# Second layer of a two-layer attention and FFN program: attention steps in pairs, projection matmuls dealt out by eighths of a unit

### What does this kernel compute?

```python
    # --- layer 0 (recurrent) ---
    ...
    # --- layer 1 (recurrent) ---   x: (16, 2048, 1024)
    xn = _layernorm(x, axis=-1)
    s = _L1_attn_ref(xn, ...)       # causal softmax(q k^T / 8) v per head, then @ Wo.T + bo
    g = _silu(_L1_ffn_ref(xn, L1_ffn_weight))   # xn @ sign(weight).T
    x = x + s * g
    return x
```

### Which lines change?

The attention goes in double steps d of two steps: S, S, then O, O of the double step before, then the projection matmuls. At the first O of a pass the matmuls stand ahead of the two O instead. The units are no longer placed whole: the matmuls of a block's units and halves are dealt out evenly over its double steps, by single matmuls (`PARTS`), so that a unit can begin in one double step and end in another; `FILLS[d]` names the units that end in d, which is where the other engines handle them. There are four `PT` buffers instead of three. Output halves of block Q stand in block Q + 3 instead of Q + 2, with 24 halves in the last block instead of 16. ScalarE takes two exponentials and then `rinv_act`; VectorE takes two masks, then `on_dve`, then the evacuations.

```diff
--- before.py
+++ after.py
@@ -122,31 +122,38 @@
     return out
 
 
+ND = NT1
+OUT_OF = {3: (0,), 4: (1,), 5: (2,), 6: (3,), 7: (4, 5, 6)}
+
+
 def fill_order():
 
 
-
-    fills = {t: [] for t in range(2 * NT1)}
-    for C in range(1, 9):
-        units = [("u", C, u) for u in range(26)] if C < 8 else []
-        halves = [("o", j, h) for P in ((C - 3,) if C < 8 else (5, 6)) if P >= 0
-                  for j in range(4 * P, 4 * P + 4) for h in range(2)]
-        items, t0, n = spread(units, halves), T0[C - 1], T0[C] - T0[C - 1]
-        n //= NPR
-        for p in range(NPR):
-            a, b = len(items) * p // NPR, len(items) * (p + 1) // NPR
-            for i, x in enumerate(items[a:b]):
-                at = 1 if i < 2 else 1 + (i - 1) * (n - 1) // (b - a - 1)
-                fills[t0 + n * p + at].append(x)
-        if C < 8:
-            fills[T0[C] - 1] += [("u", C, u) for u in range(26, NU)]
-    return fills
-
-
-FILLS = fill_order()
+    parts, whole = {d: [] for d in range(ND)}, {d: [] for d in range(ND)}
+    for P in range(8):
+        units = [("u", P + 1, u) for u in range(26)] if P < 7 else []
+        halves = [("o", j, h) for Q in OUT_OF.get(P, ()) for j in range(4 * Q, 4 * Q + 4)
+                  for h in range(2)]
+        items, d0, n = spread(units, halves), T0[P] // 2, (T0[P + 1] - T0[P]) // 2
+        for d in range(n):
+            a, b = EC * len(items) * d // n, EC * len(items) * (d + 1) // n
+            while a < b:
+                x, c = items[a // EC], min(b, EC * (a // EC + 1))
+                parts[d0 + d].append((x, a % EC, c - EC * (a // EC)))
+                if c % EC == 0:
+                    whole[d0 + d].append(x)
+                a = c
+        if P < 7:
+            rest = [("u", P + 1, u) for u in range(26, NU)]
+            parts[d0 + n - 1] += [(x, 0, EC) for x in rest]
+            whole[d0 + n - 1] += rest
+    return parts, whole
+
+
+PARTS, FILLS = fill_order()
 
 FIRST_UNITS = [(0, u) for u in range(NU)]
-FILL_LIST = [("u", C, u) for C, u in FIRST_UNITS] + [x for t in range(2 * NT1) for x in FILLS[t]] + [
+FILL_LIST = [("u", C, u) for C, u in FIRST_UNITS] + [x for d in range(ND) for x in FILLS[d]] + [
     ("o", j, h) for j in range(28, 32) for h in range(2)]
 FILL_NO = {x: n for n, x in enumerate(FILL_LIST)}
 
@@ -341,7 +348,7 @@
 
     qt = [m(512) for _ in range(4)]
     kt, vt = m(2 * S), m(2 * S)
-    PT = [m(1024) for _ in range(3)]
+    PT = [m(1024) for _ in range(4)]
     rinv = [m(1024).bitcast(F32) for _ in range(2)]
     opair = [m(512), m(512)]
 
@@ -1600,38 +1607,40 @@
         else:
             e.wait_ge(o_ev, 2 * a + b + 1)
 
-    def u_pe(e, C, u):
+    def u_pe(e, C, u, a=0, b=EC):
         n, ps = NU * C + u, bank("u", C, u)
-        if u == 0:
-            e.wait_ge(c_in[C % 2], slot(C))
-        if n == 0:
-            e.wait_ge(g_ev, NSUB * NT)
-        if C == 0 and u in (0, 8, 16, 26):
-            e.wait_ge(l1_in[(0, 8, 16, 26).index(u)], 16)
-        bank_free_pe(e, "u", C, u)
+        if a == 0:
+            if u == 0:
+                e.wait_ge(c_in[C % 2], slot(C))
+            if n == 0:
+                e.wait_ge(g_ev, NSUB * NT)
+            if C == 0 and u in (0, 8, 16, 26):
+                e.wait_ge(l1_in[(0, 8, 16, 26).index(u)], 16)
+            bank_free_pe(e, "u", C, u)
+            if u in (24, 25):
+                e.wait_ge(u_sqd, n_sqd(C, u))
+            if u == 34:
+                e.wait_ge(b_out, C + 1)
         xT = c_xT[C % 2]
-        if u < 16:
-            W, oc = (Wq, Wk)[u // 8], u % 8
-            for ec in range(EC):
+        if u == 34:
+            mm = e.matmul(ps[:, 0:8], ones8, b_dg, start=True, stop=True)
+        for ec in range(a, b) if u < 34 else ():
+            first, last = ec == 0, ec == EC - 1
+            if u < 16:
+                W, oc = (Wq, Wk)[u // 8], u % 8
                 mm = e.matmul(grp(ps, 128), W[:, D * ec + 128 * oc:D * ec + 128 * oc + 128],
-                              grp(xT, D)[:, :, 128 * ec:128 * ec + 128], start=(ec == 0),
-                              stop=(ec == EC - 1))
-        elif u in (24, 25):
-            e.wait_ge(u_sqd, n_sqd(C, u))
-            for oc in range(EC):
-                mm = e.matmul(ps[0:8, :], bsel[:, 8 * oc:8 * oc + 8], u_sqk[u - 24][oc],
-                              start=(oc == 0), stop=(oc == EC - 1))
-        elif u == 34:
-            e.wait_ge(b_out, C + 1)
-            mm = e.matmul(ps[:, 0:8], ones8, b_dg, start=True, stop=True)
-        else:
-            W, i = (Wv, u - 16) if u < 24 else (Wf, u - 26)
-            t, half = i // 2, i % 2
-            for ec in range(EC):
+                              grp(xT, D)[:, :, 128 * ec:128 * ec + 128], start=first, stop=last)
+            elif u in (24, 25):
+                mm = e.matmul(ps[0:8, :], bsel[:, 8 * ec:8 * ec + 8], u_sqk[u - 24][ec],
+                              start=first, stop=last)
+            else:
+                W, i = (Wv, u - 16) if u < 24 else (Wf, u - 26)
+                t, half = i // 2, i % 2
                 mm = e.matmul(ps, xT[:, D * t + 128 * ec:D * t + 128 * ec + 128],
                               W[:, D * ec + 512 * half:D * ec + 512 * half + 512],
-                              start=(ec == 0), stop=(ec == EC - 1))
-        mm.then_inc(u_ps, 1)
+                              start=first, stop=last)
+        if b == EC:
+            mm.then_inc(u_ps, 1)
 
     def u_dve(e, C, u):
         n, ps = NU * C + u, bank("u", C, u)
@@ -1793,7 +1802,7 @@
             for h in range(2):
                 W = ones64 if i else vt[:, b0 + 128 * jb + 64 * h:b0 + 128 * jb + 64 * h + 64]
                 mm = e.matmul(ps_o[i][64 * h:64 * h + 64, 512 - w:512], W,
-                              PT[t % 3][:, 512 * h:512 * h + w], start=first, stop=last)
+                              PT[t % 4][:, 512 * h:512 * h + w], start=first, stop=last)
         mm.then_inc(h_O, 1)
 
     def E_act(e, t):
@@ -1802,14 +1811,14 @@
         if t == T0[C]:
             e.wait_ge(*evac(NU * C + 34))
         e.wait_ge(h_S, t + 1)
-        if t >= 3:
-            e.wait_ge(h_O, t - 2)
-        e.activation(grp(PT[t % 3], 512)[:, :, 0:w], grp(ps_s[t % 2], 512)[:, :, 0:w], AF.Exp,
+        if t >= 4:
+            e.wait_ge(h_O, t - 3)
+        e.activation(grp(PT[t % 4], 512)[:, :, 0:w], grp(ps_s[t % 2], 512)[:, :, 0:w], AF.Exp,
                      bias=b_sh[:, 8 * C + p:8 * C + p + 1], scale=0.125).then_inc(h_E, 1)
 
     def mask_dve(e, t):
         if ATT[t][7]:
-            pv = grp(PT[t % 3], 512)[:, :, 0:128]
+            pv = grp(PT[t % 4], 512)[:, :, 0:128]
             e.wait_ge(h_E, t + 1)
             e.tensor_tensor(pv, pv, tri01.unsqueeze(1).broadcast_to((128, 2, 128)),
                             ALU.mult).then_inc(h_D, 1)
@@ -1863,17 +1872,19 @@
         e.dma_start(out=o_x1[z], in_=x1_d[128 * j:128 * j + 128, :]).then_inc(o_xin[z], 16)
         e.dma_start(out=o_g1[z], in_=g1_d[128 * j:128 * j + 128, :]).then_inc(o_gin[z], 16)
 
-    def o_pe(e, j, half):
-        if half == 0:
-            e.wait_ge(o_in[j % 2], slot(j))
-        if j == 0 and half == 0:
-            e.wait_ge(l1_in[4], 16)
-        bank_free_pe(e, "o", j, half)
-        for oc in range(EC):
+    def o_pe(e, j, half, a=0, b=EC):
+        if a == 0:
+            if half == 0:
+                e.wait_ge(o_in[j % 2], slot(j))
+            if j == 0 and half == 0:
+                e.wait_ge(l1_in[4], 16)
+            bank_free_pe(e, "o", j, half)
+        for oc in range(a, b):
             mm = e.matmul(bank("o", j, half), ot[j % 2][:, 128 * oc:128 * oc + 128],
                           Wo[:, D * oc + 512 * half:D * oc + 512 * half + 512],
                           start=(oc == 0), stop=(oc == EC - 1))
-        mm.then_inc(o_ps, 1)
+        if b == EC:
+            mm.then_inc(o_ps, 1)
 
     def o_dve(e, j, half):
         cs = slice(512 * half, 512 * half + 512)
@@ -1901,8 +1912,9 @@
         elif b == 0 and a + 1 < 28:
             o_sp(e, a + 1)
 
-    def fill_pe(e, kind, a, b):
-        (u_pe if kind == "u" else o_pe)(e, a, b)
+    def fill_pe(e, d):
+        for (kind, x, y), a, b in PARTS[d]:
+            (u_pe if kind == "u" else o_pe)(e, x, y, a, b)
 
     def fill_dve(e, kind, a, b):
         (proj_dve if kind == "u" else o_dve)(e, a, b)
@@ -1933,14 +1945,14 @@
             proj_sp(e, C, u)
         for x in LOADS[-1]:
             visit_sp(e, *x)
-        for t in range(2 * NT1):
-            if t == T0[2]:
+        for d in range(ND):
+            if 2 * d == T0[3]:
                 o_sp(e, 0)
-            bl, v, first = ATT[t][0], ATT[t][1], ATT[t][10]
+            bl, v, first = ATT[2 * d][0], ATT[2 * d][1], ATT[2 * d][10]
             if first:
                 for x in LOADS.get(4 * NPR * bl + v, ()):
                     visit_sp(e, *x)
-            for x in FILLS[t]:
+            for x in FILLS[d]:
                 fill_sp(e, *x)
         for j in range(28, NT):
             o_sp(e, j)
```

(50 more changed lines are left out.)

### Where does the old version spend its time?

The page is one execution under the profiler, slowest core; times in us unless marked ns, Lnnn a source line. Parts: engine busy times, 40 slices in busy tenths (PEclk is TensorE's granted clock), DMA queues, the critical chain, the costliest instruction groups (busy, mean ns, idle before and its releaser), DMA issues.

```text
span 3268.7 us, 49708 instructions; the slowest of 8 cores (3254.1 to 3268.7 us)
## 1 busy us (share of the span) xinstructions
PE 2747.1 (84%) x15566; PEld 1232.5 (38%) x15566; DVE 2077.6 (64%) x3157; ACT 1859.4 (57%) x2468; POOL 300.2 (9%) x512
## 2 busy tenths in 40 slices
PE   3366655678677999999999998799999999999996
PEld 2233333333333444444444444333333333333332
DVE  7899999965564787777887888443342326434233
ACT  5677777765454244444444444346676773567794
POOL 0000011110010000000000000121111112111100
PEclk9977777789888999999999999899999999999998
DMA  7433354443765112212212122645455436745564
GB/s 235 139 110 121 112 172 163 151 134 113 265 235 204 42 53 77 75 56 75 73 61 75 57 76 92 218 126 141 134 126 157 119 95 194 189 134 133 140 180 146
DMA packets 321764, 424.87 MB, mean 130 GB/s; under 512 B 215132, under 2 KB 225372, under 8 KB 319334
## 3 DMA queue, kind: packets, MB, share of 16 engines
q1 hardware_dynamic: 278310, 276.43, 30.1%
q0 software_dynamic: 43200, 145.26, 12.5%
HBM read 276.39 MB, written 145.23 MB: 129 GB/s over the span
## 4 chain that ended last, share of the span: by engine, by line
PE 60%; issue 17%; DVE 11%; ACT 6%; DMA 5%; DVEq 0%; SPq 0%; ACTq 0%; POOL 0%; POOLq 0%
PE ps_o L1795 9%; PE ps_u L1397 8%; PE ps_o L1404 8%; PE ps_s L1419 7%; PE ps_u L1616 6%; PE ps_u L1631 6%; PE ps_s L1777 6%; DVE mem L436 3%; PE ps_u L1873 3%; PE ps_s L1246 2%; PE ps_s L534 2%; DMA s_tm<-mem 2%; DMA mem<-x_in 1%; DVE mem L434 1%; ACT mem L1807 1%
## 5 line engine op out<-in xcount | busy, mean ns | idle before, releaser
L1807 ACT ACTIVATE mem<-ps_s,front_small 128x1024 bf16<-128x1024 f32 (+3 forms) x640 | 591.8, 991 | 283.8 <-PE ps_s L1777 281.9
L534 PE MATMUL ps_s<-identb_sb,mem 128*128 128x128 bf16 x2016 | 184.6, 249 | 235.5 <-ACT mem L564 103.4
L1397 PE MATMUL ps_u<-mem 128*128 128x512 bf16 (+1 forms) x1536 | 337.8, 363 | 4.6 <-DMA mem<-xqT 4.6
L1419 PE MATMUL ps_s<-mem 128*128 128x512 bf16 x1408 | 339.5, 384 | 0.0
L1404 PE MATMUL ps_o<-mem 128*128 128x512 bf16 (+1 forms) x1536 | 336.4, 362 | 0.0
L1493 ACT ACTIVATE mem<-ps_u 128x512 f32<-128x512 f32 x192 | 107.8, 562 | 380.8 <-PE ps_u L1397 239.0
L534 PEld LDWEIGHTS ps_s<-identb_sb,mem 128*128 128x128 bf16 x2016 | 153.6, 112 | 287.0 <-issue 266.7
L1531 DVE TENSOR_TENSOR mem<-mem,ps_o 128x512 f32<-128x512 f32 x192 | 123.1, 641 | 208.3 <-PE ps_o L1404 124.3
L1616 PE MATMUL ps_u<-mem 128*128 128x512 bf16 x1024 | 243.3, 385 | 12.6 <-DVE mem L1643 12.5
L1795 PE MATMUL ps_o<-mem 128*64 128x512 bf16 (+3 forms) x1280 | 239.6, 370 | 14.9 <-DVE mem L1837 6.9
L1631 PE MATMUL ps_u<-mem 128*128 128x512 bf16 x1024 | 232.5, 380 | 9.0 <-ACT mem L1677 8.5
(11 more groups left out here) (184 smaller groups left out, 3963.4 us busy)
## 6 DMA issues: line engine op xcount, KB each, us to landing
mem<-x_in SPq DMA_DIRECT2D x64, 512.0 KB, 4.1
mem<-x_in SPq DMA_DIRECT2D x16, 1024.0 KB, 8.1
s_tm<-mem POOLq DMA_DIRECT2D x32, 512.0 KB, 4.7
mem<-s_tm SPq DMA_DIRECT2D x32, 512.0 KB, 5.6
x<-mem POOLq DMA_DIRECT2D x32, 512.0 KB, 7.3
g<-mem POOLq DMA_DIRECT2D x32, 512.0 KB, 3.5
mem<-x SPq DMA_DIRECT2D x32, 512.0 KB, 5.7
mem<-g SPq DMA_DIRECT2D x32, 512.0 KB, 7.2
```

Of the source, the lines that this page charges most:

```text
L534: mm = e.transpose(ps[:, 128 * b:128 * b + 128], x[:, 128 * b:128 * b + 128], identb)
L1397: mm = e.matmul(grp(pb[n % 2][:, 0:nw], 128), xT[:, 128 * ec:128 * ec + 128], gu_cols(w_g, ec, si), start=(ec == 0), stop=(ec == EC - 1))
L1419: mm = e.matmul(grp(pb[4 + half], 128), f_hT[d % 2][:, 128 * ic:128 * ic + 128], w_d.rearrange("p (c i r) -> p c i r", i=IC, r=128)[:, 4 * ...
L1807: e.activation(grp(PT[t % 3], 512)[:, :, 0:w], grp(ps_s[t % 2], 512)[:, :, 0:w], AF.Exp, bias=b_sh[:, 8 * C + p:8 * C + p + 1], scale=0.12 ...
```

### What were the times without the change?

| | |
|---|---|
| measured time, median of 3 executions | 3283.78 us |
| span of the profiled execution (core 1, slowest) | 3268.7 us |
| spans of the 8 cores | 3254.1 to 3268.7 us |
| busy over the span: TensorE, VectorE, ScalarE | 84%, 64%, 57% |
| granted TensorE clock from 2149 to 3200 us | 1.00 |
| tail behind the last attention step | 3227 to 3268.7 us |

### Faster or slower?

Slower: a run takes 0.56% more time than it did.

The changed kernel took 3297.55 us (median; 3283.73 us before in the same comparison), a ratio of 1.0056 with a 95% interval of 1.0037 to 1.0074: a little slower. The profiled execution has a span of 3293.2 us on its slowest core, 3 (3268.7 us before).

The account below looks back on a forecast made before the run. It took TensorE to bound seven of the last third's eight blocks. Its terms, 58 - 10 + 8 + 6 - 38, gave about 25 us faster: 3257 us, range 3220 to 3290, with 0.82 for within 2%.

Parts of the forecast that it names:

- The saved switches: Score/value changes in TensorE: double steps halve them, about 0.09 us a step, 58 us over 640 steps.
- more stretches of projection matmuls: Double steps nearly always have their own stretch, about 0.13 us to enter and leave: 320 against roughly 240, 10 us back.
- The waits at the pass starts: Longer passes: cover of about 2.3 us for a 3.7 us chain; 1 to 1.5 us waiting in 32 to 40 passes.
- the far case: All 64 pass starts: evacuations queue behind the multiply and hold projection banks, about 2 us each; time near 3340 us.
- The fourth block: Even dealing removes steps waiting at ScalarE's pace while TensorE has projection work left, perhaps 8 us.
- the step pitch of ScalarE: Between projection units the ScalarE exponential sets the pitch: 9.15 us for nine steps, 1.02 us each.
- The pair of the third and the last block: Eight output halves (14 us) move from third to last block, where TensorE needs about 17.5 us a pass: gain some 6 us.
- The strongest counter-case: Waits at all 64 pass starts grow to about 2 us (128 us), near 3340 us; slower by over 2% got 0.04.

### Why was the prediction wrong?

It forecast 3257 us, about 25 us faster, within 3220 to 3290 us; measured were 3297.55 us, 0.56% slower.

**The main cause.** The change does save TensorE's time, but gives back more in waits at the starts of passes. TensorE's waits from 2150 us to the last attention step rose from 20 to 90 us. Two things in the new order make them. The first values of a pass wait for a multiply on VectorE, whose way (last ones pair, logarithm, exponential, multiply) takes some 3.9 us, and evenly dealt projection matmuls cover only part of it. And the evacuations of projection units stand behind that multiply in VectorE's order, so that the two projection banks stay taken. With only the evacuations put ahead of the multiply, the waits for those evacuations fell from 36.8 to 6.1 us and the eight blocks became 33 us shorter together. The time of that kernel was 3268 us in one execution, 29 us less than the changed kernel; since the kernel before took some 8 us less in that comparison than in the first, 21 to 29 us of it are the edit's. With eight projection matmuls in each of the first two double steps of a pass as well (not in the last block), the kernel took 3243 us, 1.1% below the kernel before (0.7 to 1.5%).

**The saved switches: right.** The prediction put the step at 0.88 us with about 0.1 us for each change between scores and values, and 58 us saved less 10 us for more stretches of projection matmuls. Two steps now take 1.52 instead of 1.76 us, which is 77 us if all 320 double steps save as much. The stretches rose from 177 (the prediction took some 240) to 320, at roughly 0.1 us each, which takes about 15 us back. What is left, 62 us, agrees with the some 60 us that went on the two cores compared: 52 us outside the waits, and an estimated 8.5 us that the half clock (below) took back.

**The waits at the pass starts: right in kind, half in size.** This is the step that failed. The prediction gave 1 to 1.5 us in 32 to 40 passes and took 35 to 45 us for it, 38 us in its sum; those factors alone reach 32 to 60 us. 70 us came. It counted the missing cover of the multiply, but treated the banks behind it as the far case. They were the ordinary one, above all where a pass has only two double steps: the first and fifth block rose from 84 to 91 and from 100 to 107 us, and with evacuations first they fell to 81.5 and 97.5 us, below the kernel before. It also left out that the four scores of a double step need both score banks, so that their second pair waits for an exponential: 22.3 us in 43 waits.

**The clock: left out.** The prediction had no term for it. In the eight blocks TensorE stood at 1.2 instead of 2.4 GHz for 10 to 17 us on each core, against at most 1.4 us before, an estimated 5 to 8.5 us of lost time.

**The fourth block: too much.** Even dealing was to give perhaps 8 us there; the block fell from 189.5 to 187 us. With eight projection matmuls in each of the first two double steps of a pass, and evacuations first, it took 180.5 us. So waits at its pass starts held a gain back; whether there was a gain from the step pitch of ScalarE, as forecast, is not shown.

**The pair of the third and the last block: wrong.** A gain of 6 us was forecast from moving eight output halves. The third block did fall by 11 us, but the last rose from 150 to 165 us. In the old kernel, moving the halves and nothing else gave minus 12.5 and plus 22 us. Eight halves are 64 matmuls of 512 columns, about 14 us; in the changed kernel's last block the waits also rose from 1.5 to 14 us (core 1 before, core 3 after), nearly all at pass starts. But the halves are not the whole of it, since with them moved back, in the double order, the last block still took 167.5 us. There TensorE ran with a mean granted clock of 0.92, that is at 1.2 instead of 2.4 GHz for a sixth of the time, against 1.00 before. When the same block, with the same 16 halves, got its projection matmuls at the pass starts, it took 148.5 us at a clock of 1.00, although TensorE waited 19 us in it, in pieces of at most 0.6 us, and 20 us in the other, in pieces of up to 1.5 us. So with 16 halves a wait at the start of a pass cost more than itself. With 24 halves, dealt evenly, the half clock was 0 to 7 us and explains at most 3.5 of the 15 us. What stays open is why, with 24 halves and covered starts, the last block took 185 us: TensorE had 24 to 38 us at half clock there, and on core 0 28.6 us of waiting for loads of attention outputs, but nothing was run that takes those loads alone away.

**The sum.** The terms give 24 us and so 3260 us, not 3257. Set against the runs: apart from the waits they give 62 us where 52 came, and for the waits 38 us where 70 came. The two gaps come to 42 us, which is the way from 24 us faster to blocks that are 18 us longer.

**The strongest counter-case** named the banks behind the multiply, and that mechanism is what happened; its size (2 us in all 64 passes, for which its terms give 3350 us and not 3340) was too large, and it should have been half in the likeliest case.

### What carries over to other kernels?

Work that stands between the end of one loop and the start of the next is cover for the chain that joins them: before dealing it out evenly, measure that chain (here 3.9 us) and leave that much at the joint. When a queue has one instruction that waits long (here the multiply), put those that free another engine's buffers ahead of it; that alone took 33 us out of the eight blocks here. And covering a wait can leave the time unchanged as long as a second wait of the same length stands behind the first: in the third, fourth and seventh block neither cover nor evacuations first alone changed more than 2 us, and both together took out 5 to 7 us in each.

### What did the runs show of the hardware?

Changing the form of the matmuls costs TensorE about 0.1 us. In the changed kernel pairs of 512 columns follow each other after 0.21 to 0.22 us within values and ones, but 0.32 us pass from the last pair to a projection matmul of 128 by 128. The Trainium skill, "TensorEngine Tiling (Array Packing)", Key Properties, says that "Mode switching requires drain"; the trace agrees.

Short idle times can be followed by half clock for the work behind them. In the last block of the changed kernel TensorE (core 3) idled 0.61 us and then 0.93 us at a pass start, and then ran at half clock (rows of one us each; the clock is the third number from the right):

```profile
3148.00:3149.00 1.00, 0.15 (x1) 0.00 (x0) 0.69 (x1) 1.00 (x3) 0.00 (x0) 1.00 1.06 421
3149.00:3150.00 1.00, 0.92 (x6) 0.61 (x8) 0.00 (x0) 1.00 (x2) 0.53 (x1) 0.60 1.03 395
3150.00:3151.00 1.00, 1.00 (x8) 0.17 (x5) 0.00 (x0) 0.08 (x1) 0.02 (x1) 0.50 1.05 357
3151.00:3152.00 1.00, 1.00 (x6) 0.18 (x4) 0.00 (x0) 0.38 (x1) 0.00 (x0) 0.50 1.33 265
3152.00:3153.00 1.00, 1.00 (x8) 0.30 (x5) 0.00 (x0) 1.00 (x2) 0.00 (x0) 0.70 0.48 119
```

The full-width pairs there took 0.42 us instead of 0.21 us. The Trainium skill, "TensorE: Matmul & The Clock Gate", Part 1, says that a monitor sets the gate by how busy the engine has been recently. The trace agrees as far as the half clock came behind such idle times, but they do not always bring it: in that block core 7 waited the same 14.0 us and had no half clock (164.5 us), core 3 had 6.8 us of it (167.2 us). What decides between the two is not shown.
